# Channel attention with depthwise convolution: the rest channels of k and q change places

## What was changed

q and k swap their treatment for the rest channels. q_rest is now the tile of VectorE, and since only four chunks of q are wanted it is 512 wide: chunks 0 and 1 in 64 partitions, chunks 2 and 3 in the other 64. k_rest, all eight chunks, holds 32 channels of two image rows in each 64 partitions, and is convolved on TensorE once in two steps as four 64x64 tiles for each tap. Its projection goes to tiles of 32 output columns. Its transposed pixels come out for two rows at once, so that the k operand of the scores gets a part of its own, double buffered, and the head that holds channels of both parts takes two products. The order of fills, transposes, pair convolutions and squares within a step changes with it. The diff is cut to its core: norms, biases, masks and edge handling follow the new layout.

```diff
-CHUNK_HALVES, ROW_PAIRS = "own chunks, others", "even rows, odd rows"
-TILES = {"k0": (8, C, None), "q0": (4, 0, None), "k_rest": (4, C + P, CHUNK_HALVES), "q_rest": (4, P, ROW_PAIRS),
+CHUNK_HALVES, OWN_HALVES, ROW_PAIRS = "own chunks, others", "own chunks 0 and 1, 2 and 3", "32 channels of two rows"
+TILES = {"k0": (8, C, None), "q0": (4, 0, None), "q_rest": (2, P, OWN_HALVES), "k_rest": (8, C + P, ROW_PAIRS),
          "v0": (8, 2 * C, None), "v_rest": (4, 2 * C + P, CHUNK_HALVES)}
 NAMES = list(TILES)
 SLOTS = {name: n for name, (n, _, _) in TILES.items()}
+FILLS = {"k0": 4, "q0": 2, "q_rest": 2, "k_rest": 4, "v0": 4, "v_rest": 2}
+QUAD = 32
...
-DVE_TILES = ["k0", "q0", "k_rest"]
-U_RING = {"k0": 4, "q0": 4, "k_rest": 4, "q_rest": 2}
+DVE_TILES = ["k0", "q0", "q_rest"]
+PIXEL_BANKS = {"k0": 4, "q0": 2, "q_rest": 1}
+U_RING = {"k0": 4, "q0": 4, "q_rest": 4, "k_rest": 2}
...
-        tiles = STAGE2 if g >= SETS1 else ["q_rest"] + DVE_TILES if g % 2 else DVE_TILES
-        return [(g, m, j) for m in tiles for j in range(SLOTS[m] // 2)]
+        tiles = STAGE2 if g >= SETS1 else DVE_TILES + ["k_rest"] if g % 2 else DVE_TILES
+        return [(g, m, j) for m in tiles for j in range(FILLS[m])]
...
+        if r % 2:
+            order += [("k0", r - 1, 0), ("k0", r - 1, 1), ("pair", r - 1, 1, 0), ("pair", r - 1, 1, 1)]
+            order += [("k0", r - 1, 2), ("k0", r - 1, 3), ("q0", r - 1, 0), ("q0", r - 1, 1)]
+            order += [("k_rest", r - 1, 0, 0), ("k_rest", r - 1, 0, 1), ("q_rest", r - 1, 0)]
+            order += [("k_rest", r - 1, 1, 0), ("k_rest", r - 1, 1, 1)]
+        elif r:
+            order += [(m, r - 1, j) for m in DVE_TILES for j in range(PIXEL_BANKS[m])]
...
-        pair_diag = sb("pair_diag", [P, 2, 3, P])
+        pair_diag = sb("pair_diag", [P, 2, 3, REST])
...
-        conv = {"k0": two(0, 8), "q0": two(16, 4), "k_rest": two(24, 4), "q_rest": [conv_mem[:, 32:36]] * 2,
+        conv = {"k0": two(0, 8), "q0": two(16, 4), "q_rest": two(24, 2), "k_rest": [conv_mem[:, 28:36]] * 2,
...
-        k_t = qk_mem[:, 0:2 * C * CHUNKS].rearrange("p (x c s) -> p x c s", x=2, s=CHUNKS)
+        k0_t = qk_mem[:, 0:2 * P * CHUNKS].rearrange("p (x c s) -> p x c s", x=2, s=CHUNKS)
+        k_rest_t = [qk_mem[:, 2 * P * CHUNKS:2 * C * CHUNKS].rearrange("p (x c s) -> p x c s", x=2, s=CHUNKS),
+                    ao_main[:, :, :].rearrange("p s w -> p (s w)").rearrange("p (x c s) -> p x c s", x=2, s=CHUNKS)]
...
-                        parts = [(bank, P, s, g)]
+                        parts = [(bank, col, P, s, 2, g)]
                         if halves == CHUNK_HALVES:
-                            parts = [(bank[REST * half:REST * (half + 1)], REST, OWN * half + s, g) for half in range(2)]
+                            parts = [(bank[REST * half:REST * (half + 1)], col, REST, OWN * half + s, 2, g) for half in range(2)]
+                        elif halves == OWN_HALVES:
+                            parts = [(bank[REST * half:REST * (half + 1), 0:W], col, REST, 2 * half + j, 1, g) for half in range(2)]
                         elif halves == ROW_PAIRS:
-                            parts = [(bank[REST * half:REST * (half + 1)], REST, s, g - 1 + half) for half in range(2)]
-                        for to, width, s, x_set in parts:
-                            pe.matmul(to, w_main[:, col:col + width], x_ring[:, x_set % 2, s:s + 3:2, :], start=True, stop=False)
-                        last.append((parts, col))
-                    for parts, col in last:
-                        for to, width, s, x_set in parts:
+                            parts = [(bank[QUAD * n:QUAD * (n + 1)], col + QUAD * (n // 2), QUAD, s, 2, g - 1 + n % 2) for n in range(4)]
+                        for to, c, width, s, chunks, x_set in parts:
+                            pe.matmul(to, w_main[:, c:c + width], x_ring[:, x_set % 2, s:s + 2 * chunks - 1:2, :], start=True, stop=False)
+                        last.append(parts)
+                    for parts in last:
+                        for to, c, width, s, chunks, x_set in parts:
                             rows, slot = slice(REST * (s % 2), REST * (s % 2 + 1)), CHUNKS + s // 2
-                            mm = pe.matmul(to, w_rest[rows, col:col + width], x_ring[rows, x_set % 2, slot:slot + 2, :],
+                            mm = pe.matmul(to, w_rest[rows, c:c + width], x_ring[rows, x_set % 2, slot:slot + chunks, :],
                                            start=False, stop=True)
...
-            def convolve_row_pair(r, j):
-
-
-                if r == 0:
+            def convolve_pairs(r, e):
+
+
+                if r == 0 and e == 0:
                     pe.wait_ge(diag_made, 2)
-                f = ("row_pair", r, j)
-                pe.wait_ge(u_evac, u_count(r + 3, "q_rest"))
-                free_small(f)
+                pe.wait_ge(u_evac, u_count(r + 3, "k_rest"))
+                for group in range(2):
+                    free_small(("pair", r, e, group))
                 for n in range(6):
                     ahead, dx = n // 3, n % 3
-                    mm = pe.matmul(small_bank(f), pair_diag[:, ahead, dx, :],
-                                   u["q_rest"][:, (r // 2 + ahead) % U_RING["q_rest"], 2 * j:2 * j + 2, dx:dx + W], start=n == 0, stop=n == 5)
-                mm.then_inc(small_ready, 1)
-
-            def convolved(m, r):
-
-                if m in DVE_TILES:
-                    pe.wait_ge(taps_done[m], tap_count(m, r, LAST))
-                if m == "q_rest":
-                    pe.wait_ge(small_evac, small_index["row_pair", r, 1] + 1)
+                    for group in range(2):
+                        rows = slice(REST * group, REST * (group + 1))
+                        for half in range(2):
+                            s = 4 * e + 2 * half
+                            mm = pe.matmul(small_bank(("pair", r, e, group))[REST * half:REST * (half + 1)],
+                                           pair_diag[rows, ahead, dx, :],
+                                           u["k_rest"][rows, (r // 2 + ahead) % U_RING["k_rest"], s:s + 2, dx:dx + W],
+                                           start=n == 0, stop=n == 5)
+                        if n == 5:
+                            mm.then_inc(small_ready, 1)
...
+            def rest_to_pixels(r):
+                f = ("q_rest", r, 0)
+                pe.wait_ge(taps_done["q_rest"], tap_count("q_rest", r, LAST))
+                free_small(f)
+                bank = small_bank(f).rearrange("p (x e l c) -> p x l e c", x=2, e=2, l=2)
+                for half in range(2):
+                    for l in range(2):
+                        mm = pe.transpose(bank[:, half, l], conv["q_rest"][r % 2][:, l, P * half:P * (half + 1)], ident[:, :])
+                mm.then_inc(small_ready, 1)
+
+            def pairs_to_pixels(r, e):
+
+                pe.wait_ge(small_evac, small_index["pair", r, e, 1] + 1)
+                for half in range(2):
+                    f = ("k_rest", r, e, half)
+                    free_small(f)
+                    bank = small_bank(f).rearrange("p (q j l g c) -> p g l j q c", q=2, j=2, l=2, g=2)
+                    for group in range(2):
+                        for l in range(2):
+                            mm = pe.transpose(bank[:, group, l], conv["k_rest"][0][:, 4 * e + 2 * group + l, P * half:P * (half + 1)],
+                                              ident[:, :])
+                    mm.then_inc(small_ready, 1)
+
             def make_scores(r):
-                pe.wait_ge(small_evac, max(small_index["k_rest", r, 1], small_index["q_rest", r - r % 2, 1]) + 1)
+                pe.wait_ge(small_evac, max(small_index["q_rest", r, 0], small_index["k_rest", r - r % 2, 1, 1]) + 1)
                 for h in range(HEADS):
                     heads = slice(HC * h, HC * (h + 1))
                     for half in range(2):
-                        mm = pe.matmul(psum[0:LQ, 4 + h // 2, LK * (h % 2):LK * (h % 2 + 1)],
-                                       q_t[:, r % 2, half, heads, :].rearrange("p c s -> p (c s)"),
-                                       k_t[:, half, heads, :].rearrange("p c s -> p (c s)"),
-                                       start=r == 0 and half == 0 and h % 2 == 0, stop=r == ROWS1 - 1 and half == 1,
-                                       skip_group_check=True)
+                        k_parts = []
+                        if h <= V0_HEADS:
+                            k_parts += [k0_t[:, half, HC * h:min(HC * (h + 1), P), :]]
+                        if h >= V0_HEADS:
+                            k_parts += [k_rest_t[r % 2][:, half, max(HC * h - P, 0):HC * (h + 1) - P, :]]
+                        at = LK * (h % 2)
+                        for n, k_part in enumerate(k_parts):
+                            wide = k_part.shape[1] * CHUNKS
+                            mm = pe.matmul(psum[0:LQ, 4 + h // 2, at:at + wide],
```

(140 more changed lines are left out.)

94 lines of the change are left out of this document (42 added, 52 removed).

## The computation

```python
# x: (2, 192, 256, 256); 8 heads of 24 channels
def conv_ref(x, qkv_w, dw_w, proj_w, temperature):
    qkv = einsum('oc,bchw->bohw', qkv_w, x)                 # 192 -> 576 channels, pointwise
    qkv = conv_general_dilated(qkv, dw_w, (1, 1), 'SAME', feature_group_count=576)   # 3x3 depthwise
    q, k, v = split(qkv, 3, axis=1)
    q, k, v = (t.reshape(b, 8, 192, -1) for t in (q, k, v)) # a row is a channel and one of 8 chunks of 32 rows
    attn = einsum('bhcn,bhdn->bhcd', l2norm(q), l2norm(k)) * temperature
    out = einsum('bhcd,bhdn->bhcn', softmax(attn), v)
    return einsum('oc,bchw->bohw', proj_w, out.reshape(b, 192, 256, 256))
out = x + conv_ref(group_norm(x, 32), ...)
```

## Where the time went without the edit

| | |
|---|---|
| time, median of 2 runs | 1845.66 us (1833.4 to 1857.91) |
| the profiled execution's own time | 1840.08 us |
| its span, slowest core | 1838.3 us (cores 1810.7 to 1838.3) |
| VectorE busy | 1627.2 us (89%) |
| TensorE matmuls busy | 1432.4 us (78%) |
| ScalarE busy | 1026.9 us (56%) |
| mean granted TensorE clock by core | 0.920 to 0.951 |

### Its profile

The page is one execution under the profiler, slowest core; times in us unless marked ns, Lnnn a source line. Parts: engine busy times, 40 slices in busy tenths (PEclk is TensorE's granted clock), DMA queues, the critical chain, the costliest instruction groups (busy, mean ns, idle before and its releaser), DMA issues.

```text
span 1838.3 us, 16328 instructions; the slowest of 8 cores (1810.7 to 1838.3 us)
## 1 busy us (share of the span) xinstructions
PE 1432.4 (78%) x5602; PEld 705.8 (38%) x5602; DVE 1627.2 (89%) x1175; ACT 1026.9 (56%) x2281; POOL 132.4 (7%) x145
## 2 busy tenths in 40 slices
PE   0003678887888899889889899889885788888897
PEld 0001124544444445445444445445352333333342
DVE  6776497999999999999999989899878999999970
ACT  0000558777787777677787767676553333343321
POOL 0000000000000000000001000000000010101111
PEclk9999999999999999999999888898786898999888
DMA  9997654474465456436446446445336899999999
GB/s 316 341 345 186 137 127 91 89 152 95 89 138 113 88 120 137 102 82 137 92 92 154 87 80 138 84 100 115 70 103 170 221 269 278 292 269 286 297 245 240
DMA packets 174178, 301.84 MB, mean 164 GB/s; under 512 B 9840, under 2 KB 150960, under 8 KB 164880
## 3 DMA queue, kind: packets, MB, share of 16 engines
q1 hardware_dynamic: 131904, 196.72, 39.5%
q0 software_dynamic: 26064, 78.91, 23.1%
q10 hardware_dynamic: 16128, 25.17, 4.2%
HBM read 183.32 MB, written 50.34 MB: 127 GB/s over the span
## 4 chain that ended last, share of the span: by engine, by line
PE 29%; ACT 23%; DVE 21%; DMA 19%; issue 8%; SPq 0%; POOL 0%; ACTq 0%; POOLq 0%; DVEq 0%
DVE conv_mem L1007 18%; PE psum L473 9%; PE psum L496 9%; DMA result<-second_mem 9%; DMA u_mem<-x_k 7%; ACT ao_main L717 6%; PE psum L478 5%; ACT second_mem L742 5%; ACT u_mem L673 5%; PE psum L526 4%; ACT qk_mem L696 3%; ACT ao_rest L717 2%; ACT result L730 2%; DVE qk_mem L926 2%; DMA v_rows<-conv_mem 1%
## 5 line engine op out<-in xcount | busy, mean ns | idle before, releaser
L1007 DVE SCALAR_TENSOR_TENSOR conv_mem<-u_mem,taps,conv_mem 128x1024 f32<-128x1024 f32 (+1 forms) x814 | 1304.4, 1678 | 4.9 <-ACT u_mem L673 4.0
L473 PE MATMUL psum<-x_ring,w_main 128*128 128x512 f32 (+1 forms) x1104 | 442.3, 653 | 144.5 <-ACT u_mem L673 130.8
L673 ACT ACTIVATE u_mem<-psum,u_bias 128x512 f32<-128x512 f32 x382 | 242.1, 687 | 301.8 <-PE psum L478 247.5
L473 PEld LDWEIGHTS psum<-x_ring,w_main 128*128 128x128 f32 (+1 forms) x1104 | 139.1, 173 | 335.0 <-issue 169.5
L478 PE MATMUL psum<-x_ring,w_rest 64*128 64x512 f32 (+1 forms) x1104 | 247.8, 666 | 0.0
L496 PE MATMUL psum<-u_mem,pair_diag 128*128 128x512 f32 x384 | 188.3, 644 | 33.7 <-ACT qk_mem L696 33.7
L526 PE MATMUL psum<-qk_mem 128*96 128x192 f32 x1024 | 193.3, 352 | 23.0 <-ACT qk_mem L696 23.0
L526 PEld LDWEIGHTS psum<-qk_mem 128*96 128x96 f32 x1024 | 178.7, 178 | 44.6 <-ACT qk_mem L696 26.9
L717 ACT ACTIVATE ao_main<-conv_mem 128x256 f32<-128x256 f32 x448 | 181.9, 427 | 0.2
L518 PEld LDWEIGHTS psum<-ident,conv_mem 128*128 128x128 f32 x1152 | 128.3, 144 | 128.5 <-issue 100.3
L518 PE MATMUL psum<-ident,conv_mem 128*128 128x128 f32 x1152 | 163.5, 287 | 11.5 <-ACT conv_mem L703 11.0
(11 more groups left out here) (97 smaller groups left out, 831.0 us busy)
## 6 DMA issues: line engine op xcount, KB each, us to landing
u_mem<-x_k SPq DMA_DIRECT2D x23, 2048.0 KB, 19.8
x_ring<-x_k SPq DMA_DIRECT2D x34, 1024.0 KB, 8.6
result<-second_mem POOLq DMA_DIRECT2D x32, 1024.0 KB, 7.5
x_ring<-x_v SPq DMA_DIRECT2D x18, 1024.0 KB, 14.8
x_ring<-x_k SPq DMA_DIRECT2D x68, 256.0 KB, 9.4
result<-second_mem POOLq DMA_DIRECT2D x32, 512.0 KB, 5.3
logits_mem<-second_mem POOLq DMA_DIRECT2D x32, 512.0 KB, 7.7
v_rows<-conv_mem SPq DMA_DIRECT2D x16, 1024.0 KB, 11.0
```

The lines of the kernel that those rows point to most:

```text
L473: pe.matmul(to, w_main[:, col:col + width], x_ring[:, x_set % 2, s:s + 3:2, :], start=True, stop=False)
L673: ins = act.activation(rows, bank, ACT.Identity, bias=u_bias[:, i:i + 1])
L1007: dve.scalar_tensor_tensor(acc, u[m][:, (g + dy) % 4, :, dx:dx + W], taps[:, i, k:k + 1], before, ALU.mult, ALU.add).then_inc(taps_done[m], 1)
```

## On the chip

Change in run time: +3.9%.

The changed kernel takes 1901.16 us (median of 11 runs) against 1834.02 us for the kernel before (10 runs on the same chip): ratio 1.039, 95% interval 1.036 to 1.042. It is slower by 3.9%.

What follows compares the result with a forecast made beforehand. The prediction took the loop of TensorE and ScalarE to bound stage 1, VectorE just behind. Terms of +1.7, +1 and -3.5 us summed to -0.8 us for two steps, -13 us over 16 pairs: 1840 us profiled to 1830, range 1780 to 1890.

Steps and rivals of the forecast that it cites:

- the one about waits: TensorE in stage 1: other work between pair convolution, transposes and scores gives back an estimated 3.5 us for two steps.
- The two gaps named: Stretch before the scores of an even step in stage 1, where TensorE stands 2.38 and 1.47 us.
- VectorE as a mere second: Stage 1: the loop of TensorE and ScalarE sets the pace, with VectorE only just behind it.
- the 119 us taken from VectorE: Seven halved taps a step in stage 1 save VectorE 3.7 us a step, 119 us in all, mostly not collected.
- The price of the new tap: VectorE in stage 1: a 512-wide tap estimated at 0.75 us, against 1.28 us for the tap it replaces.
- TensorE's new work: Depthwise part in stage 1, two steps: 24 instructions (11.9 us) become 96 in 64x64 tiles (13.6 us), +1.7 us.
- The products into 32 columns: Projection on TensorE in stage 1: no added cost if four 32-column tiles run abreast.
- The score products: TensorE in stage 1: split score products, together with twice the pair evacuations, cost an estimated +1 us for two steps.
- The rival named for slower: Projection: 32-column tiles run only two abreast, about +96 us less the 13, 1920 us; slower by over 2% had chance 0.25.

## Review

### Why the prediction was wrong

Forecast was 1830 us, 13 us quicker than before counted over the pairs of steps, within 1780 to 1890; measured was 1901.16 us, ratio 1.039 (1.036 to 1.042).

**The main cause of the loss is the place of the row-pair tile's projection fills within an odd input set.** They read two sets of the input, and moving them from the front to the end releases both sets together. Moving q_rest's fills to the end in the kernel before, with nothing else of the change, alone costs 3.0% (ratio 1.030, 1.024 to 1.035). Moving k_rest's to the front in the changed kernel takes 1.039 down to 1.015 (1.005 to 1.025). The loss has two parts. At the start, the third set is asked for only after all fills of the second, TensorE stands 12.5 us for it and 4.4 us for the next, and the stage is 17.7 us late. In the steady steps, two sets of loads are issued 3 us apart, 8 and 5 us ahead of GpSimd's accumulating transfer for k0. In every second step that transfer then takes 10.7 to 13.4 us from issue to landing, where all of them took 7.0 to 9.4 us before; most of the difference is that its first packet moves 4.4 to 6.1 us after the issue and not 1.4 us. ScalarE's second product waits for that transfer (67.6 us in the 960 us of 330 to 1290, 26.5 before), and its evacuations and TensorE wait behind it; 40.9 us are lost. With the row-pair fills back in front the wait for the transfer was 24.9 us. Holding back just the one load of the two that is needed later, with the order of fills kept, brought every such transfer to 6.9 to 7.6 us, ScalarE's wait for it to 21.1 us and the ratio to 1.014 (1.011 to 1.017).

**The step that failed** was the one about waits: the new order of fills and evacuations was said to give TensorE back some 3.5 us for two steps, because other work stands between pair convolution, transposes and scores. It looked only at gaps on TensorE and put at nothing what the same reordering does to the time at which an input buffer comes free. The two gaps named did shrink: the one ahead of the pair convolution went from 31.3 to 0.0 us in the 960 us, the one ahead of the scores from 20.2 to 16.0, together 2.5 us for two steps. But TensorE's waits as a whole rose from 105 to 137 us, about 2.5 us more for two steps (7.5 to 10). They came up ahead of the k0 transposes (9.6 to 42.4 us), ahead of the projection into 32 columns (38.4, where that into 64 had 14.9) and ahead of the transposes of the pair tile (18.9 us, new).

**VectorE as a mere second** held. The forecast said that most of the 119 us taken from VectorE would not be collected, as its first taps already waited for ScalarE's squares ("in nearly every step" was too much: the first tap of k_rest waited in 19 of 28). With about 102 us less VectorE work in the kernel before, the time did not move (ratio 1.001, 0.997 to 1.004), and VectorE's waits grew from 40 to 132 us. The price of the new tap was right too: a 512-wide tap was estimated at 0.75 us and took 0.747. The Trainium skill, page Perfetto Trace Analysis, section Identifying the Most-Contended Engine, has the engine of highest occupancy optimized first; by that rule it would have been VectorE, at 89% of the span, and the run with less of its work shows no gain here.

**TensorE's new work** was overpriced for the pair convolution, and the old was too. The new was put at 13.6 us for two steps: 96 instructions at the 0.14 us that 64x64 tiles took in groups of 8. In groups of 48 they took 0.112 us, 10.8 us together. The old was put at 11.9 us, a mean over stretches of different clock: with a granted clock of 1.00, the higher of the two levels, twelve instructions took 5.31 to 5.39 us, and 11 of the 28 groups in the 960 us ran at a mean of 0.76 to 0.81, in part at the lower level, and took 6.5 to 7.1 us. The new groups of 48 all ran at 1.00 and took 5.38 us. At the same clock the change costs nothing here, where +1.7 us had been forecast. The products into 32 columns, said to cost nothing more, took 0.12 us each, half of the 0.25 us of those into 64 columns, so that twice as many cost the same. The score products kept TensorE busy 12.0 us for two steps before (167.8 us for 28 rows) and 12.0 us after (162.1 us for 27), with 36 of them a step for 32. In all TensorE had no more to do: 818 us busy in the 960 against 855, for 27 rows against 28, at a mean granted clock of 0.96 against 0.93.

**The rival named for slower** was that 32-column tiles run only two abreast, for 1920 us. The time came out near that number for another reason, and by luck: they run four abreast. The Trainium skill, page TensorEngine Tiling (Array Packing), section When to Use Tiling, gives four column tiles for 32 output columns; this trace agrees, with 16 instructions of 128x32 in 1.92 us where 8 of 128x64 took 1.94.

**Left open:** about 1.5% in the changed kernel with the row-pair fills in front, a size that rests on two executions 25 us apart. In the trace 7 us of it lie in the steady steps of the slowest core. By the medians of the eight cores 3.7 us come at the start, 3.0 in the steady steps and 6.6 after stage 1, where every form of the changed kernel takes 468 to 470 us and the kernel before 462, also with its fills moved. Why that part is longer was not looked into. Putting the evacuations ahead of the squares as well did not help (1.020, 1.016 to 1.024). Whether the rest of stage 1 is the pair convolution's hold on both small PSUM banks, the four further score products a step or the finer evacuations was not separated.

### What to carry to other kernels

Before moving a piece of work within a fixed order, list the buffers that it is the last to read: its place decides when they come free, and so when their reloads start and what those run into. Where an engine looks full but its first instruction of each round waits, take some of its work away and time that before building the change: here a shortened tap would have shown that there was nothing to gain. When a transfer stands on the chain, look at what the other queues issue in the microseconds before it; a load that is needed a whole step later can be held back by one wait, and that returned 2.5 of 3.9%. Where a median of transfers moves, look at them one by one: here a median of 10.7 us stood for two kinds, of about 7 and about 12 us. And before a price is taken from a mean over a stretch, look at the granted clock under it.

### What the runs showed of the hardware

Products into small tiles scale down to 64x32 without a floor showing: 0.07 us for one beside its neighbours at 512 columns of float32, against 0.12 us for 128x32, 0.112 us for 64x64 and 0.25 us for 128x64. Convolving twice the data in 64x64 tiles took the same time as once in 128x128 at the same granted clock of 1.00: 5.38 us for 48 instructions, 5.31 to 5.39 us for 12.

The accumulating transfer of 1 MB is sensitive to the input sets that are loaded in front of it, 1.5 MB each. With none near, or one set issued 7 us ahead, it lands after about 7.0 us (6.98 us at 726.61 in the kernel before). With two sets issued within 3 us of each other, some 5 to 8 us ahead, it lands after 10.7 to 13.4 us, and after 10.9 to 12.1 us where nothing but the place of q_rest's fills was changed. It is then held at its start: its first packet moves 4.4 to 6.1 us after the issue and not 1.4 us, while the packets of the loads go on. The Trainium skill, page DMA: Bandwidth & Descriptors, section Queues, rings and completion order, says that each DMA engine takes turns, packet by packet, between the queues that have work. No turns show in those first microseconds: from 706.8 to 711.1 us, right behind such an issue, the queue of the loads moved 1263 packets and that of the transfer none. Whether the transfer already had work at the DMA engines then, no run shows.
